# Gated cross-attention and ternary MLP on eight cores: the first half's x and Wq each fetched as two transfers

### What is the reference?

```python
def xattn(x, ctx):                       # 16 heads of 16 channels, 77 keys per batch
    q, k, v = layernorm(x) @ Wq, ctx @ Wk, ctx @ Wv
    return softmax(q k^T per head) @ v @ Wo          # (no scale, no mask)
def ffn(x):
    w_t = lambda w: clip(round(w / mean(|w|)), -1, 1)
    return gelu(layernorm(x) @ w_t(W1).T + b1) @ w_t(W2).T + b2
x = x + tanh(g_xattn) * xattn(x, ctx_1024)           # x: 4 x 1024 x 256, f32
x = x + tanh(g_ffn)   * ffn(x)
```

### What was edited?

The load of half 0's x becomes one transfer per subtile, each with a semaphore, and each subtile's statistics wait for their own. The load of Wq becomes one transfer per 128 input channels (k). `first_query` has its loops exchanged, so that the products of k = 0 for both output halves come first and only the products of k = 1 wait for the second transfer; as both output halves now accumulate in one bank at once, only the very first product carries `start`. The second half's x keeps its one transfer, which is now issued sixth instead of fourth. `second_query` is unchanged.

```diff
-        in_x = sems("in_x")
+        in_x0, in_x1 = sems("in_x0_"), sem("in_x1")
+        in_wq = sems("in_wq")
...
-            sp.dma_start(x_s[0][:, :, :], x[0]).then_inc(in_x[0], 16)
+            for j in range(SUB):
+                sp.dma_start(x_s[0][:, j, :], x[0, :, j]).then_inc(in_x0[j], 16)
             sp.dma_start(Wk_s[:, :, :], Wk).then_inc(in_wk, 16)
-            sp.dma_start(Wq_s[:, :, :], Wq).then_inc(in_wq, 16)
-            sp.dma_start(x_s[1][:, :, :], x[1]).then_inc(in_x[1], 16)
+            for k in range(KT):
+                sp.dma_start(Wq_s[:, k, :], Wq[:, k, :]).then_inc(in_wq[k], 16)
+            sp.dma_start(x_s[1][:, :, :], x[1]).then_inc(in_x1, 16)
...
-            statistics(0, 0, 0, x_s[0], in_x[0], 16)
+            statistics(0, 0, 0, x_s[0], in_x0[0], 16)
             variance(0, 0, 0)
-            statistics(0, 0, 1, x_s[0], in_x[0], 16)
+            statistics(0, 0, 1, x_s[0], in_x0[1], 16)
...
-                pe.wait_ge(in_wq, 16)
-                for h in range(KT):
-                    for k in range(KT):
+                for k in range(KT):
+                    pe.wait_ge(in_wq[k], 16)
+                    for h in range(KT):
                         ins = nc.tensor.matmul(q_bank[0][j][:, h * P:(h + 1) * P], Wq_s[:, k, h * P:(h + 1) * P],
-                                               xT[0][:, k, j * P:(j + 1) * P], start=(k == 0), stop=(k == KT - 1))
+                                               xT[0][:, k, j * P:(j + 1) * P], start=(k == 0 and h == 0), stop=(k == KT - 1),
+                                               skip_group_check=True)
```

More of the change, by code:

```diff
@@ L150, in gated_block @@
         y = halves("y", [P, SUB, D])
-        in_x = sems("in_x")
-        in_ctx, ctx_set, in_wq, in_wk, in_wv, in_wo, in_w1, in_w2, in_small = (
-            sem(n) for n in ("in_ctx", "ctx_set", "in_wq", "in_wk", "in_wv", "in_wo", "in_w1", "in_w2", "in_small"))
+        in_x0, in_x1 = sems("in_x0_"), sem("in_x1")
+        in_ctx, ctx_set, in_wk, in_wv, in_wo, in_w1, in_w2, in_small = (
+            sem(n) for n in ("in_ctx", "ctx_set", "in_wk", "in_wv", "in_wo", "in_w1", "in_w2", "in_small"))
+        in_wq = sems("in_wq")
         stored = sems("stored")
@@ L670, in _ @@
             keys_low()
-            statistics(0, 1, 0, x_s[1], in_x[1], 16)
+            statistics(0, 1, 0, x_s[1], in_x1, 16)
             variance(0, 1, 0)
-            statistics(0, 1, 1, x_s[1], in_x[1], 16)
+            statistics(0, 1, 1, x_s[1], in_x1, 16)
             first_queries_low(0)
```

### What did one profiled run look like?

How to read it: one execution, slowest core, us unless ns; L and a number is a source line. 1 busy time by engine, 2 the same in 40 slices (tenths; PEclk the granted TensorE clock), 3 DMA queues, 4 the chain that set the end, 5 groups by cost and what they waited for, 6 DMA issues and landing times.

```text
span 51.6 us, 1349 instructions; the slowest of 8 cores (51.1 to 51.6 us)
## 1 busy us (share of the span) xinstructions
PE 44.7 (87%) x466; PEld 36.7 (71%) x466; DVE 37.7 (73%) x101; ACT 35.0 (68%) x79; POOL 19.1 (37%) x50
## 2 busy tenths in 40 slices
PE   1999658999999886999999969979999999999700
PEld 1997638858876443798888948757978898888500
DVE  3517432999956993899999999999999455929620
ACT  0905250444989999999999723699999999970000
POOL 3758843579529107106500170019000000299200
PEclk9999999999999999999999999999999999999999
DMA  0397989989993000000000000000000000000442
GB/s 0 109 375 87 208 295 308 318 248 323 316 330 114 0 0 6 0 0 13 0 0 6 0 0 0 0 0 13 0 0 0 0 0 0 0 13 0 142 170 95
DMA packets 2023, 4.50 MB, mean 87 GB/s; under 512 B 224, under 2 KB 992, under 8 KB 1760
## 3 DMA queue, kind: packets, MB, share of 16 engines
q1 hardware_dynamic: 1872, 4.33, 27.7%
q10 hardware_dynamic: 144, 0.08, 0.5%
HBM read 3.89 MB, written 0.52 MB: 85 GB/s over the span
## 4 chain that ended last, share of the span: by engine, by line
PE 43%; DVE 30%; DMA 12%; issue 3%; ACT 3%; SPq 2%; DVEq 1%
PE psum L988 14%; PE psum L1007 13%; DMA Wq_s<-Wq 12%; DVE p_lo L595 6%; DVE nm_pair L571 5%; PE psum L812 4%; PE psum L791 4%; PE psum L798 3%; DVE o_s L604 3%; DVE w_int L636 3%; DVE x L611 2%; DVE q_lo L565 1%; DVE rz L602 1%; DVE W_t L642 1%; DVE x2T_lo L616 1%
## 5 line engine op out<-in xcount | busy, mean ns | idle before, releaser
L257 POOL TENSOR_TENSOR rstd<-mean_var,neg_half 128x1 f32<-128x1 f32 x8 | 4.9, 613 | 9.9 <-DVE mean_var L538 9.8
L646 DVE TENSOR_TENSOR h_lo<-h_f,h_hi 128x512 f16<-128x512 f32 x8 | 5.4, 689 | 3.1 <-ACT h_hi L354 3.0
L1007 PE MATMUL psum<-W_t,h_hi 128*128 128x256 f16 x32 | 7.4, 273 | 0.0
L1007 PE MATMUL psum<-W_t,h_lo 128*128 128x256 f16 x32 | 7.4, 272 | 0.0
L447 ACT ACTIVATE h_f<-psum,small_s 128x256 f32<-128x256 f32 x16 | 6.8, 482 | 0.1
L306 POOL TENSOR_TENSOR y<-x,b_g 128x512 f32<-128x512 f32 x2 | 3.2, 1602 | 8.7 <-ACT b_g L437 8.7
L988 PE MATMUL psum<-x2T_lo,W_t 128*128 128x256 f16 x32 | 6.1, 273 | 0.3 <-DVE x2T_lo L616 0.3
L988 PE MATMUL psum<-x2T_hi,W_t 128*128 128x256 f16 x32 | 6.1, 272 | 0.0
L416 ACT ACTIVATE probs<-psum 128x512 f32<-128x512 f32 x10 | 5.5, 609 | 0.0
L354 ACT ACTIVATE h_hi<-h_f 128x512 f16<-128x512 f32 x8 | 5.0, 640 | 0.1
L354 ACT ACTIVATE p_hi<-probs 128x512 f16<-128x512 f32 x8 | 4.9, 642 | 0.0
(11 more groups left out here) (131 smaller groups left out, 114.3 us busy)
## 6 DMA issues: line engine op xcount, KB each, us to landing
W_s<-W SPq DMA_DIRECT2D x2, 1024.0 KB, 10.9
x_s<-x SPq DMA_DIRECT2D x2, 256.0 KB, 4.7
out<-y SPq DMA_DIRECT2D x4, 128.0 KB, 1.8
Wk_s<-Wk SPq DMA_DIRECT2D x1, 256.0 KB, 3.3
Wq_s<-Wq SPq DMA_DIRECT2D x1, 256.0 KB, 6.0
Wv_s<-Wv SPq DMA_DIRECT2D x1, 256.0 KB, 6.7
Wo_s<-Wo SPq DMA_DIRECT2D x1, 256.0 KB, 10.4
small_s<-small SPq DMA_DIRECT2D x1, 133.0 KB, 9.8
```

The source lines that it names most:

```text
L257: nc.gpsimd.tensor_tensor(rstd[w][c][:, j:j + 1], mean_var[w][c][:, j, 1:2], neg_half[:, j:j + 1], ALU.pow).then_inc(rstd_set[w][c], 1)
L646: nc.vector.tensor_tensor(h_lo[c][:, 2 * i:2 * i + 2, :], h_f[c][:, 2 * i:2 * i + 2, :], h_hi[c][:, 2 * i:2 * i + 2, :], ALU.subtract).the ...
L1007: ins = nc.tensor.matmul(y_bank[c][j][:, 0:D], part[c][:, f, cols], W2_t[:, f, :], start=(f == 0 and part is h_hi), stop=(f == FT - 1 and ...
```

### What were the times without the change?

| | |
|---|---|
| time, median of 3 runs | 53.44 us (53.24 to 54.93) |
| profiled execution, its own time | 53.29 us |
| its span, slowest core (first to last instruction) | 51.6 us |
| PE / DVE / ACT / POOL busy | 87% / 73% / 68% / 37% |
| granted TensorE clock, all cores | 0.995 to 1.000 |
| from issue to landing: x (two transfers, median) | 4.7 us |
| from issue to landing: Wk, Wq, Wv | 3.3, 6.0, 6.7 us |
| DMA moved | 4.50 MB in 2023 packets |

### What was predicted before the run?

The prediction took DVE, working without a gap once the second half's x lands, as the bound. 53.44 us plus 0.2 for that x landing later, with Wq's gain counted as 0, gave 53.6 us, range 53.1 to 54.3.

### Faster or slower?

The edit cost 1.0% of the run time.

| | before | after |
|---|---|---|
| median of 22 runs | 54.85 us (53.06 to 55.20) | 55.23 us (53.79 to 56.94) |
| runs below 54 / 54 to 56 / above 56 us | 10 / 12 / 0 | 4 / 10 / 8 |
| ratio | | 1.0104, 95% interval 1.0078 to 1.0130 |

The change made the kernel slower by 1.0%, some 0.55 us.

A forecast was written before the change was run, and what follows sets the result against it.

The forecast's parts named there:

- Within 2%: Whole kernel: time changes by less than 2% either way, chance 0.88; faster 0.03, slower 0.09.
- its first term: Start of the sum: 53.44 us, to which 0.2 was added.
- that what moves on the binding path is the landing of the second x alone: Start-up loads: the second x stands behind two more transfers and 256 packets more, so its landing moves.
- The second half's x, forecast 0.2 us later: DVE's wait for the second half's x: landing 0.2 us later, between nothing and 0.8.
- Wq's gain, forecast not to reach the end: PE's wait for Wq before the first query: at most 0.71 us to be won, counted as 0.
- the reason given: Maxima need K_hi, which stands behind the second half's x in DVE's order; an earlier query only waits longer.
- The earlier x, forecast to buy little: First half's statistics: POOL, busy with constants, computed the first rstd at 4.48 without idle time; earlier statistics find it occupied.

### Why was the prediction right in its direction and wrong in its level, its path and its size?

The predicted time was 53.6 us with a range of 53.1 to 54.3: 53.44 us for the kernel before, and 0.2 for a later landing of the second half's x. The median is 55.23, beside 54.85 for the kernel before in as many runs. "Within 2%" came true: the ratio of the lowest groups is 1.0104, which is 0.55 us where 0.2 had been forecast. Of the 1.6 us that the sum is short, 1.4 are its first term. 53.44 was the median of three runs, one of which took 54.93, and 12 of 22 runs of that kernel took 54.8 to 55.2 us. The rest is in what the change does:

- **The main cause: the split of x puts one more transfer ahead of Wk, and both Wk and the second half's x land later.** Wk landed at 6.5 to 7.0 us instead of 4.4 to 6.2. With x alone split, it landed at 6.6 to 7.7 us and the second x at 8.6 to 9.4, and the kernel took 55.63 us at least. With Wq alone split, they landed at 4.6 to 5.8 and 7.8 to 8.6, as before, and the profiled execution took 53.39. One transfer of 1 KB put ahead of Wk in the kernel before did the same as the split of x: 4.6 to 7.1 and 8.4 to 9.3 us.
- **The step that failed: that what moves on the binding path is the landing of the second x alone.** The sum had no term for Wk. PE waited 0.42 to 0.96 us for it on every core, where no core of the kernel before had waited for it. The keys' products and DVE's work on their low part stand ahead of DVE's statistics of the second half; that work and not x had been the last to come on four of eight cores already, which the slowest core, the one that was read, does not show.
- **What the wait brings with it: TensorE's clock.** It falls into PE's first microseconds of real work. On some core of many executions the clock is then not yet at its upper level, 2.4 GHz, or drops back from it to 1.2 GHz: granted clock 0.96, then 0.50 from 7.6 to 10.8 us on one core. Eight query products take 1.91 instead of 1.06 us, and the core ends 1.5 to 3.4 us late. The slowest of eight sets the time, so one suffices: in the profiled execution seven cores span at most 51.7 us and this one 54.9. Runs above 56 us came 8 times in 22, and 0 in 22 for the kernel before, and runs below 54 us 4 times against 10. On a second chip the kernel before had two runs of 14 above 56 us, so the change makes such cores more frequent and is not their only source. With four idle products put ahead of the keys all ten runs took 53.75 to 54.34 us, while the change without them took 54.99 to 55.87 in five runs on the same chip. That the kernel before has its own runs at 55 us for the same reason is likely: in a run of 54.97 us on that second chip one core spans 53.3 us at a mean granted clock of 0.968, with the rest at 0.994 or more. But none of those runs was traced, and filling was not tried there.
- **The second half's x, forecast 0.2 us later, was a path that counts, and under-sized.** In the profiled execution it landed at 8.2 to 8.8 us instead of 7.8 to 8.7; it was the last to come on four cores, by 0.05 to 0.16 us, and on the slowest of the undisturbed cores the statistics start 0.11 us later than on the slowest core before. In a second trace of the same kernel, on the other chip, it landed at 8.6 to 9.6 us, and the slowest core at the upper clock, at 52.5 us, waited 1.27 us for it after its keys were through. With Wk put between the two pieces of x, so that nothing waited for Wk, a core whose keys had started at 6.45 still waited until 9.35 for this x and spans 52.2 us. How the 0.55 us divides between Wk and this x is not settled, since no execution of the full change in the 53.8 us group was traced.
- **Wq's gain, forecast not to reach the end,** did not; but the reason given was only half of it. The 0.71 us wait for Wq existed on one core of eight, the slowest one, and the page shows that one. On the other seven the first query followed the transposes (starts of 7.22 to 7.88 us over the eight cores). With Wq alone split they started at 7.58 to 7.91.
- **The earlier x, forecast to buy little,** bought little on the core that was read, as POOL's first rstd stays at 4.46 to 4.48 us there. On other cores it bought up to 0.9 us: the first transposes start at 5.64 to 5.80 us instead of 5.64 to 6.53. All of it went into the wait for Wk.

The Trainium skill, in "TensorE: Matmul & The Clock Gate", section "HAM oscillation — how this bites in real kernels", describes such a chain: a DMA wait takes the clock down and the products behind it start at the lower level. The traces agree with the chain and differ in the length: the waits told of there are some 3 to 5 us, while here cores that had reached the upper level lost it behind waits of 0.9 to 1.6 us, one behind two waits of 0.52 and 0.65. And in "DMA: Bandwidth & Descriptors", section "Queues, rings and completion order", it says that each DMA engine consumes one queue's descriptors in ring order. The landings agree: on all cores of all eight traces the loads of SyncE's queue landed in the order of their issue. What a transfer costs those behind it does not follow from its bytes here: 1 KB in all ahead of Wk moved its landing from between 4.4 and 6.2 us to between 4.6 and 7.1.

What stays open: why the DMA rate dips between about 3.5 and 5.4 us at all, and by how much. The medians over the cores from 3.4 to 5.4 us are 190 GB/s before and 120 after, against 282 and 294 from 5.4 to 8.4 us, so what is still in flight then is late by more than its bytes explain. The number and sizes of the transfers do not set it alone: with the same transfers as the full change, but Wk issued between the two pieces of x, the median was 192 GB/s.

### What carries over to other kernels?

Before adding a transfer near the head of a queue, list every transfer behind it with its first reader and that reader's slack, on all cores and not only on the slowest: the one that pays need not be one that the change is about. Here Wk and the second half's x both paid. Take the level of a kernel whose runs fall into groups from more than three runs, since 53.44 us stood for one of 54.85. Price a new PE wait in the start-up stretch at more than its length, since on one core in some executions it costs the clock too, and the slowest core sets the time. Where such a wait can't be removed, a few idle products in it can be cheap: four took 1.5 us off the median here, though they filled it only in part.

### What did the hardware show that was not expected?

- One transfer of 16 rows of 64 bytes ahead of the weights cost 2.9% (1.0265 to 1.0323) against the lowest group of the kernel before, mostly through TensorE's clock. In the trace its five cores at the upper clock span 51.6 to 52.2 us, the other three 53.3 to 53.5.
- DMA engines counted busy 0.91 of the stretch moved 93 GB/s on a core where 0.81 busy had moved 195: the busy share says little about the rate here. With the same transfers in another order the median rate of that stretch was 192 GB/s instead of 120.
- TensorE's clock fell behind waits of 0.85 and 1.05 us on a core that had already reached the upper level (granted clock 0.96, then 0.50), and on another core, not yet there when it waited 0.86 us, stayed at the lower one until past 13 us.
